# Decoder layer kernel: residual, first read and cross attention in one block; blends of the first write moved; the last stage's units in tile order

### What does this kernel compute?

```python
x = x + attention(layernorm(x))                 # 4-bit weights, 32 heads, 8 kv heads
h = layernorm(x)
# cross-stream block on h, seen as (token, 256 channels, 4 streams)
q_in, k_in, v_in = rat_read(h, W1)              # per-channel mix of 4 streams -> 3 x 256, normalised over 256
q, k, v = q_in @ wq.T, k_in @ wk.T, v_in @ wv.T # 16 heads of 16
o = softmax(mask(rope(q) @ rope(k).T / 4)) @ v
h = rat_write(h, o, ...)                        # softplus / exp gates per token, h*A + out*B
g_in, u_in = rat_read(h, W2)
h = rat_write(h, silu(g_in @ wg.T) * (u_in @ wu.T), ...)
x = x + h
out = x + layernorm(x) @ dequant(qweight, lut4).T + bias   # 4 bit planes, 16-entry table per row
```

### What was edited?

1. `residual_read` and `cross_attention` become one function and one block, `read_attend`. The tables of cosine and sine are transposed and copied in its first two iterations, the v projection of tile i-3 is done inside iteration i, rounds 0 and 1 of the q and k projections (with their rotation and split) in the last two iterations, and v's last tile and rounds 2 and 3 behind them. In TensorE's list the products of a tile now stand ahead of the transposes of the tile before it. PSUM and SBUF are shared between the two parts; the semaphores of the DMAs are cleared at the end.
2. In `write_read` ScalarE's blends stand in front of the copies of each iteration, and 10 of the 16 quarters come in the first half instead of 8.
3. In `write_norm_forward` the 16 units go tile by tile (both halves of one tile, then the next) and not half by half, the transposes and evictions are placed anew, and `copy_z(0)` stands ahead of `exponent(3)` and `soft_exp(1)` in ScalarE's list.

```diff
-            turn(0)
-            for i in range(NT + 2):                  # TensorE, residual_read
+            turn(0)
+            for i in range(NT + 2):                  # TensorE, read_attend
                 if i + 1 < NT:
                     turn(i + 1)
                 if 1 <= i <= NT:
                     pe.wait_ge(done, i)
                     rd.turn_h(pe, i - 1)
-                if i >= 2:
-                    rd.turn_y(pe, i - 2)
-                if 1 <= i <= NT:
                     rd.products(pe, i - 1)
+                if i < 2:
+                    tables(i)
+                if i >= 2:
+                    if i == 2:
+                        pe.wait_ge(tab_done, 4)
+                    rd.turn_y(pe, i - 2, before_last=(lambda v=i - 3: project_v(v)) if i >= 3 else None)
+                if i >= NT:
+                    project(i - NT)
+            project_v(NT - 1)
+            project(2)
+            project(3)
...
+                if i >= 2:                           # VectorE, read_attend
+                    rd.finish(dve, link, i - 2)
+                if i >= NT:
+                    rope(i - NT)
+                if i == NT + 1:
+                    low(0)
...
+                if i < 2:                            # ScalarE, read_attend
+                    tables(i)
+                if i >= 2:
+                    rd.copy_y(act, i - 2)
+                if i >= 3:
+                    copy_v(i - 3)
+                if i >= NT:
+                    high(i - NT)
+            rows(0)
+            copy_v(NT - 1)
+            rows(1)
+            high(2)
+            rows(2)
+            high(3)
...
-TURN_AFTER = {0: 2, 1: 3, 3: 4, 5: 5, 6: 6, 7: 7}
-EVICT_AFTER = {4: (0, 1), 5: (2, 3), 6: (4, 5), 7: (6,)}
+TURN_AFTER = {0: 1, 2: 2, 3: 3, 5: 4, 7: 5, 9: 6, 11: 7}
+EVICT_AFTER = {3: (0,), 4: (1, 2), 5: (3, 4), 6: (5, 6), 7: (7,)}
+W1_QUARTERS = ((0, 2, 5, 6, 7, 8, 9, 10), (10, 12, 13, 14, 15, 16, 16, 16))
 def w1_quarter(b, i):
-    return Q_W1 + (Q_MLP - Q_W1) * (i + 3 * b) // (NT + 6)
+    return Q_W1 + W1_QUARTERS[b][i - b * NT // B]
...
                     if i < NT and i < (b + 1) * half + 1 and not (b and i == half):
                         wr.copy_s(act, i)
+                    for q in range(w1_quarter(b, i), w1_quarter(b, i + 1)):
+                        deq.blend(act, q)
                     if b * half < i <= (b + 1) * half:
                         wr.copy_od(act, i - 1)
...
-                    for q in range(w1_quarter(b, i), w1_quarter(b, i + 1)):
-                        deq.blend(act, q)
...
-        units = [(b * half + i, g) for b in range(B) for g in range(2) for i in range(half)]
+        units = [(i, g) for i in range(NT) for g in range(2)]
...
             turn_z(0)
-            turn_z(1)
-            for u in range(4 * half):
+            for u in range(2 * NT):
                 unit(u)
                 if u in TURN_AFTER:
                     turn_z(TURN_AFTER[u])
...
             root(1)
+            copy_z(0)
             wr.exponent(act, 3)
             wr.soft_exp(act, 1)
-            copy_z(0)
             normalise(1)
```

More of the change, by code:

```diff
@@ L835, in __init__ @@
         self.hT = hT or [sb(f"{name}hT{i}", [P, D])[:] for i in range(2)]
-        self.yn = [sb(f"{name}yn{i}", [P, n_out * XH]) for i in range(2)]
+        self.yn = yn or [sb(f"{name}yn{i}", [P, n_out * XH])[:] for i in range(2)]
         self.st, self.mv = sb(name + "st", [P, NT, n_out, 6]), sb(name + "mv", [P, NT, n_out, 2])
@@ L886, in turn_y @@
                 pe.wait_ge(self.yc, nb * (i - 1) + n1)
+            if b and before_last:
+                before_last()
             for n in range(n0, n1):
@@ L1130, in merge_step, with carver, sb, read_attend @@
     return X_FROM + 3 * e // 2
-def cross_attention(nc, inT, qkvT, swapT, cos_r, sin_r, mask, ident, ident_r, ident_bf, ring, o_all, kept, deq):
+def carver(flat):
+    at = [0]
+    def sb(name, shape, dt=F32):
+        n = int(np.prod(shape[1:]))
+        s = flat[:, at[0]:at[0] + n]
+        at[0] += n
+        if dt != F32:
+            s = s.bitcast(dt)
+        dims = "abcd"[:len(shape) - 1]
+        return s.rearrange(f"p ({' '.join(dims)}) -> p {' '.join(dims)}", **dict(zip(dims, shape[1:])))
+    return sb
+def read_attend(nc, a, acc, ident, ident_bf, ident_r, eps, h, mask, half_mask, ones, deq, loads, early, pos, inv, qkvT, swapT,
+                cos_r, sin_r, rw, rw_src, gam, bet, inT, x1_kept, o_all, kept):
+    x_t = a["x"].rearrange("b (t p) d -> (b t) p d", p=P)
     scale = XHD ** -0.5
@@ L1142, in cross_attention @@
         sb, psum, sem = scope(nc, ctx)
+        with ExitStack() as lease:
+            sbl, _, _ = scope(nc, lease)
+            x1, room = sbl("x1", [P, NT, D]), sbl("r_room", [P, GH * S])
+        ring = [sb(f"x_ring{n}", [P, 2, GH, S], F32R) for n in range(RING)]
+        hq, hk = ([r[:, w] for r in ring] for w in range(2))
+        pT = sb("x_pT", [P, N_S, S])
+        lent = carver(room[:])
+        wide = pT[:].rearrange("p n s -> p (n s)")
+        l_st, l_mv = lent("r_st", [P, NT, 2, 6]), lent("r_mv", [P, NT, 2])
+        l_sd, l_r, l_t = (lent(f"r_{n}", [P, NT]) for n in ("sd", "r", "t"))
+        posf, ang, n_i, n_f, red, wrap = (lent("a_pos", [P, NT]), lent("a_ang", [P, NT, 8]),
+                                          lent("a_ni", [P, NT, 8], I32), lent("a_nf", [P, NT, 8]),
+                                          lent("a_red", [P, 2, NT, 8]), lent("a_wrap", [P, 2, NT, 8]))
+        ang_sin, ang_cos = lent("a_sin", [P, NT, 8]), lent("a_cos", [P, NT, 8])
+        pp = [psum(f"x_pp{i}", [P, S]) for i in range(2)]
+        ps = [psum(f"x_ps{i}", [P, S]) for i in range(2)]
+        both = psum("x_pe", [P, 2, S])
+        pe_ = [both[:, i] for i in range(2)]
+        p_w, p_t = psum("x_pw", [P, S]), psum("x_pt", [P, S])
+        pt = pp
+        rd = Read(nc, ctx, "r1", h, rw, gam, bet, 3, ident, eps, half_mask, inT, ps, [both], [p_w, p_t],
+                  hT=[wide[:, n * D:(n + 1) * D] for n in range(2)], lent=lent,
+                  yn=[wide[:, 2 * D + n * 3 * XH:2 * D + (n + 1) * 3 * XH] for n in range(2)])
+        loaded = [sem(f"r_loaded{i}") for i in range(NT)]
+        chain, turned, added, var_ready, sd_ready, done, moved = (sem(f"r_{n}") for n in (
+            "chain", "turned", "added", "var", "sd", "done", "moved"))
+        made, shaped, angles_in, rw_in, consts_in, ready, trig = (sem(f"a_{n}") for n in (
+            "made", "shaped", "in", "rw", "consts", "ready", "trig"))
+        masked, swapped, spread_done = (sem(f"a_{n}") for n in ("masked", "swapped", "spread"))
         cosT, sinT = sb("x_cosT", [P, TOK]), sb("x_sinT", [P, TOK])
-        last = sb("x_ring", [P, 2, GH, S], F32R)
-        hq = [r[:, 0] for r in ring] + [last[:, 0]]
-        hk = [r[:, 1] for r in ring] + [last[:, 1]]
         sel = sb("x_sel", [P, GH])
@@ L1159, in cross_attention @@
         rt = sb("x_rt", [P, QT, GH])
-        ps = [psum(f"x_ps{i}", [P, S]) for i in range(2)]
-        pe_ = [psum(f"x_pe{i}", [P, S]) for i in range(2)]
-        pp = [psum(f"x_pp{i}", [P, S]) for i in range(2)]
-        p_w, p_t = psum("x_pw", [P, S]), psum("x_pt", [P, S])
-        (ones, sel_made, picked_rows, zeroed, ms_zero, tab_turned, tab_done, proj, prod1, prod2, y_done, hi_done, lo_done,
+        (aug, sel_made, picked_rows, zeroed, ms_zero, tab_turned, tab_done, proj, prod1, prod2, y_done, hi_done, lo_done,
          v_proj, v_done, s_done, m_done, ms_hi, ms_done, max_turned, max_done, e_done, exp_done, pv_done, ot_done,
@@ L1168, in cross_attention @@
             "vproj", "v", "s", "m", "msh", "msd", "maxt", "max", "e", "exp", "pv", "ot", "outt", "rt", "o"))
+        cast = sem("x_cast")
         stored = [sem(f"x_stored{r}") for r in range(len(ROUNDS))]
-        loaded = [sem(f"x_loaded{g}") for g in range(NG)]
+        fed = [sem(f"x_loaded{g}") for g in range(NG)]
+        ctx.callback(lambda: retire(nc, stored + fed))
         block = ctx.enter_context(nc.Block())
@@ L1174, in group @@
             return g // (NG // B), g % (NG // B)
-        def v_out(i):
-            h = i // 2 % 2
-            return (p_w, p_t)[i % 2][:, h * XH:(h + 1) * XH]
+        v_out = p_t[:, XH:2 * XH]
         def q_rows(g):
-            return hq[g % RING][:]
+            return hq[g % RING]
         def k_rows(g):
-            return hk[g % RING][:]
+            return hk[g % RING]
         @block.sync
         def _(sp):
+            for dst, src in early:
+                sp.dma_start(dst, src).then_inc(angles_in, 16)
+            sp.dma_start(rw[:], rw_src).then_inc(rw_in, 16)
+            for i in range(NT):
+                sp.dma_start(x1[:, i, :], x_t[i]).then_inc(loaded[i], 16)
+            for dst, src in loads:
+                sp.dma_start(dst, src).then_inc(consts_in, 16)
+            for i in range(NT):
+                sp.wait_ge(added, 2 * i + 2)
+                sp.dma_start(x1_kept[:, i, :], x1[:, i, :]).then_inc(moved, 16)
             def store(r):
```

(187 more changed lines are left out.)

213 lines of the change are left out of this document (44 added, 169 removed).

### What did one profiled run look like?

How to read it: one execution, slowest core, us unless ns; L and a number is a source line. 1 busy time by engine, 2 the same in 40 slices (tenths; PEclk the granted TensorE clock), 3 DMA queues, 4 the chain that set the end, 5 groups by cost and what they waited for, 6 DMA issues and landing times. The chain is left out here.

```text
span 1828.9 us, 21013 instructions
## 1 busy us (share of the span) xinstructions
PE 1602.4 (88%) x6880; PEld 1062.5 (58%) x6880; DVE 1357.6 (74%) x2078; ACT 912.7 (50%) x1682; POOL 577.6 (32%) x463
## 2 busy tenths in 40 slices
PE   4799999999999999999999898667999657888799
PEld 3466666666666666666666665465555336445444
DVE  7788888887788788788788775773677588568961
ACT  3354454555554544544555443234368666557620
POOL 2346445455455454554554443102110100000000
PEclk9999999999999999999999999677989755899899
DMA  4001111111111110110100100412443200010111
GB/s 179 23 24 58 35 37 45 35 47 35 35 47 35 35 58 24 50 43 24 58 24 24 47 12 23 169 47 50 101 84 45 89 1 0 1 35 12 47 63 40
DMA packets 30963, 84.20 MB, mean 46 GB/s; under 512 B 6006, under 2 KB 7304, under 8 KB 30600
## 3 DMA queue, kind: packets, MB, share of 16 engines
q1 hardware_dynamic: 30856, 82.87, 15.3%
HBM read 70.27 MB, written 12.58 MB: 45 GB/s over the span
## 5 line engine op out<-in xcount | busy, mean ns | idle before, releaser
L518 DVE SCALAR_TENSOR_TENSOR acc<-pj,sc_o,acc 128x1024 f32<-128x1024 f32 x232 | 293.9, 1280 | 89.3 <-PE pj L649 86.0
L518 DVE SCALAR_TENSOR_TENSOR q_acc<-pj,sc_q,q_acc 128x1024 f32<-128x1024 f32 x224 | 286.5, 1279 | 34.0 <-PE pj L649 28.6
L628 POOL TENSOR_TENSOR prob<-prob,inv_total 128x512 f32<-128x512 f32 (+3 forms) x256 | 189.6, 745 | 385.2 <-DVE inv_total L560 385.2
L649 PE MATMUL pj<-ctx_hi,w_o 128*128 128x512 f32 x528 | 237.1, 449 | 25.6 <-ACT spare L407 12.2
L649 PE MATMUL pj<-zT_hi,w_q 128*128 128x512 f32 x512 | 224.9, 439 | 4.4 <-PEq L81 3.1
L649 PE MATMUL pj<-ctx_lo,w_o 128*128 128x512 f32 x528 | 207.8, 393 | 0.0
L461 ACT ACTIVATE prob<-ps,low_max 128x512 f32<-128x512 f32 (+3 forms) x256 | 134.2, 527 | 144.4 <-DVE low_max L553 144.3
L649 PE MATMUL pj<-zT_lo,w_q 128*128 128x512 f32 x512 | 203.3, 397 | 0.0
L703 PE MATMUL ps<-kT,qT 128*128 128x512 f32 (+3 forms) x512 | 186.7, 447 | 10.4 <-ACT prob L461 10.3
L727 PE MATMUL pv<-probT,v 128*128 128x512 f32 (+3 forms) x512 | 169.4, 433 | 0.0
L649 PEld LDWEIGHTS pj<-ctx_hi,w_o 128*128 128x128 f32 x528 | 99.0, 188 | 110.6 <-DVE acc L518 43.1
(11 more groups left out here) (330 smaller groups left out, 3104.2 us busy)
## 6 DMA issues: line engine op xcount, KB each, us to landing
raw_o<-in_w_o SPq DMA_DIRECT2D x33, 512.0 KB, 3.6
raw_q<-in_w_q SPq DMA_DIRECT2D x32, 512.0 KB, 3.6
x_ring<-qk_kept SPq DMA_DIRECT2D x64, 128.0 KB, 4.4
ln_x<-in_x SPq DMA_DIRECT2D x8, 512.0 KB, 7.4
raw_kv<-in_w_k SPq DMA_DIRECT2D x8, 512.0 KB, 3.5
raw_kv<-in_w_v SPq DMA_DIRECT2D x8, 512.0 KB, 4.5
x<-in_x SPq DMA_DIRECT2D x8, 512.0 KB, 7.0
x_kept<-x SPq DMA_DIRECT2D x8, 512.0 KB, 2.9
```

The lines of the kernel that those rows point to most:

```text
L518: dve.scalar_tensor_tensor(out=dst, in0=pj[slot][:], scalar=scale, in1=dst, op0=ALU.mult, op1=ALU.add).then_inc(evac_v, 1)
L628: pool.tensor_tensor(prob[:, k % PROBS, 0:w], prob[:, k % PROBS, 0:w], inv_total[:, n:n + 1].to_broadcast([P, w]), ALU.mult).then_inc(norm ...
L649: ins = pe.matmul(pj[slot][:, b * S:(b + 1) * S], lhs, part[:, b * S:(b + 1) * S], start=n == 0, stop=n == 1)
```

### How long did it take before?

| | |
|---|---|
| median of 3 runs | 1828.81 us (1828.51 to 1830.58) |
| the profiled execution, its span | 1830.57 us, 1828.9 us |
| TensorE busy | 1602.4 us (88%) |
| VectorE busy | 1357.6 us (74%) |
| ScalarE busy | 912.7 us (50%) |
| GpSimd busy | 577.6 us (32%) |

### What did the forecast say?

The prediction took the end to be bound by the last normalised tiles, then TensorE's units, with three stretches each handing on its gain. 10 + 6 + 7 less about 1 is 22 us, giving 1807 us, range 1795 to 1821.

### Did it help?

Faster: a run takes 1.0% less time than it did.

The changed kernel took 1810.42 us (median of 4 runs, 1808.36 to 1814.53) against 1829.15 us before (4 runs): 18.7 us less, a ratio of 0.9899 with a 95% interval of 0.9886 to 0.9911. The profiled execution took 1809.05 us with a span of 1807.3 us. The profiled execution before took 1830.57 us, so the two traces differ by 21.5 us, 2.8 us more than the medians: a lead read from them carries that much of the scatter between executions. Busy time hardly moved (TensorE 1594.4 us, VectorE 1357.9 us, ScalarE 909.9 us): the same work waits less.

The account below looks back on a forecast made before the run.

Parts of the forecast that it names:

- the last stage: Last stage: in tile order TensorE stays busy from unit 0, which starts about 1697.5 us; end near 1816, 10 us less.
- the first write: First write: with blends earlier VectorE's 6.87 us idle time goes; softplus sum starts 6 to 7 us sooner, 6 counted.
- the joint block: Read and start of attention: 3 us for the stage plus 4 us before the first scores, less about 1 us.
- the read: Read and attention: products ahead of transposes take up to 1.2 us per tile off VectorE's 2.24 us wait; 3 us counted.
- the path to the first scores: Before the first score matmul at 1284.03 us: tables and v leave the path, the DRAM round trip remains; 4 us.
- clearing semaphores: Cost set against the gains: about 1 us taken off the sum.
- The delay of ScalarE's exponents: Last stage: later exponents wait for later transposes, some 6 us of delay on VectorE, hidden by the backlog of units.
- The doubt: Read: TensorE at its low clock also has v's projection to do, about 10.7 us per tile against a 10.1 us period.
- the prediction's way to a slower kernel: Read and last stage: TensorE limits read tiles, rotation delays statistics, late exponents starve the end; 1838 us, slower chance 0.04.
- third term: Read and path to the first scores: 3 us and 4 us sooner, less about 1 us for clearing semaphores.

### Why was the prediction right, and where its parts were off?

The forecast was 1807 us, between 1795 and 1821 us, from three terms: 10 us in the last stage, 6 us in the first write, and 6 us in the joint block (3 us in the read, 4 us on the path to the first scores, less 1 us for clearing semaphores). Measured were 1810.42 us against 1829.15 us. The main cause of the 18.7 us are the two reordered lists, not the joint block that is most of the diff: with the last stage's new lists alone (units in tile order, one copy moved) the kernel was 8.4 us faster, with ScalarE's blends of the first write moved alone 8.2 us, and with the joint block alone 0.5 us, which is no measurable difference (2.9 us faster to 2.0 us slower). The three add up to 17.1 us; the 1.6 us that are missing are within what the runs scatter.

- **The last stage, 10 us forecast, 8.4 us measured: right in kind, a little large.** The step was that in tile order TensorE has two units (13.7 us) to do for each tile, so that it stays busy once unit 0 runs (it does, but for one wait of 1.4 to 1.6 us), and that unit 0 can start near 1697.5 us if the copy of tile 0 goes ahead of an exponent and a softplus. With this part alone unit 0 started at 1697.31 us, the last unit ended at 1816.70 us (1816 us forecast) and the kernel took 1820.86 us against 1829.23 us. With the tile order but the copy at its old place it took 1825.84 us against 1829.43 us: 3.6 us are the order's (with the new places of transposes and evictions), and about 4.8 us are the copy's place in the new order. The prediction had one wait wrong: it let unit 0 wait for the copy of tile 0 in the kernel before, but that copy was done at 1701.83 us, and what held unit 0 until 1704.77 us were the transposes of tile 1, ahead of it in TensorE's list, which waited 7.74 us for their normalised tile. The new order takes them out of the way, and only then does the copy's place count; so its list says, since the copy moved alone in the old order was not run.
- **The delay of ScalarE's exponents, said to be hidden behind the backlog of units: nearly right.** The copy of tile 2 waited 5.57 us for its transposes, and two exponents were late by it. From unit 0 to the end TensorE then waits once, 1.57 us at 1746.42 us, for a copy of ScalarE that stands behind a wait for VectorE; that much was not hidden.
- **The first write, 6 to 7 us forecast and 6 us counted: right in kind, a little small.** The reason given was VectorE's 6.87 us of idle time for blends and the four last blends behind all copies. With the blends alone the time from the last delivered group to the softplus sum fell from 53.2 to 44.3 us, and the kernel was 8.2 us faster. The forecast was sized by the largest wait; all of VectorE's waits for blends there fell from 19.2 to 10.6 us.
- **The read, 3 us forecast: undersized.** The doubt was that TensorE at its low clock would become the limit of a tile with v's projection in its list. It did not: VectorE's waits for the products of the first seven tiles fell from 16.2 to 6.9 us in all, and the last tile of h came 7.0 us sooner. The low clock that the doubt took for granted rose as well: from 1215 to 1225 us the granted clock was 1.00 against 0.67 before. How much of the 7.0 us is the clock's and how much the order's was not run apart.
- **The path to the first scores, 4 us: right** (4.6 us), although, as the prediction's way to a slower kernel feared, the first rotation stands ahead of the last tile's statistics and leaves TensorE 5.41 us idle.
- **What the joint block is worth at the end, 6 us: wrong.** The step that failed is that the lead of the first scores was carried through the attention unchanged, with only 1 us taken off for clearing semaphores. Of 11.6 us, 6.3 us were gone at the last group of heads. The scores start at the low clock: 0.60 behind the first maximum against 1.00 before, and 0.85 against 1.00 in the next stretch. At 0.60 the 47 matmuls to the first copy of the maxima take 15.3 us and not 12.1 us, at 0.85 the next 89 take 22.1 us and not 19.0 us; the rest of the attention takes 109.5 us in both. Two joint-block kernels with matmuls added ahead of the scores confirm it at both levels: where the clock was whole for the first stretch it took 12.0 us, where it was not 15.7 us. With the joint block alone the attention gave back 8.2 of 11.6 us. The clearing of the semaphores, forecast at about 1 us, comes with 1.4 us: VectorE's gap at the barrier grew from 0.32 to 1.69 us.
- **Why the clock falls there is open.** The Trainium skill, page "TensorE: Matmul & The Clock Gate", Part 1, says that the throttled state is the default and that activity releases it. The trace agrees as far as the fall follows a stretch in which TensorE idled 5.41 and 6.27 us; but with those two gaps filled with matmuls, down to 1.1 us each, the clock fell all the same, 4.4 us into the scores (0.67 in the first stretch), and with the filling twice as long it held for the first stretch and fell to 0.78 in the second. The page also gives the clock's two states as 1.2 and 2.4 GHz; a row's 0.60 is then a mean over both, and its 0.50 between 1272 and 1282 us is the lower one.

So the total was right because the two larger gains were forecast by the right mechanism, and in part by luck. The last stage was 1.6 us too large and the first write 2.2 us too small, which nearly cancel. Inside the third term a lead forecast 4.6 us too small (7 us against 11.6 us at the first scores) was offset by a give-back of 6.3 us that had no term at all. The price of 1838 us for the way to a slower kernel had no sum behind it, and its three parts did not come to a slower kernel: TensorE did not become the limit of the read, the rotation ahead of the last tile's statistics left TensorE idle but the first scores still came 11.6 us sooner, and the late exponents cost one wait of 1.57 us.

### What carries over to other kernels?

When the last stage is a row of equal products behind a slower producer, order them so that each arrival releases more work than the time to the next one; then the end is close to the start of the first product plus their sum, and bringing forward the one copy that lets the first product start moves the end with it (4.8 us for the place of one line). First read from the list what the first product really waits for: here, by TensorE's list, the copy could count only once the transposes of another tile no longer stood ahead of it. Joining two blocks moves the start of the second one, but here over half of what was won was lost because TensorE entered it at the low clock: read the granted clock in the windows behind the junction before the lead is counted. Time each part of a large change by itself: here most of the diff was worth 0.5 us by itself, within the scatter, and some thirty changed lines 16.6 us.

### What did the runs show of the hardware that was not expected?

- The same 47 matmuls in the same order took 12.03 to 12.06 us or 15.28 to 15.69 us by the granted clock alone (1.00, 0.60, 0.67).
- Filling TensorE's idle time with matmuls ahead of the scores moved the low clock to a later place, but did not remove it. With the long filling the first stretch rose from 0.60 to 1.00 and the second fell from 0.85 to 0.78; with the short one they were 0.67 and 0.78. The two stretches together took 31.0 us before, 37.4 us in the changed kernel, 35.5 us with the long filling and 39.3 us with the short one.
- An fp32 matmul of 128x512 is recorded as two of about 0.43 us each: 10 of them in the kernel are x20 and 8.75 us, 5 are x10 and 4.45 us.
- With 16 semaphores of DMAs cleared in a block of their own behind the joint block, VectorE's gap at the barrier was 1.4 us longer: 1.69 or 1.70 us in all four kernels with the joint block, 0.32 us in the four without it. The clears and the added block were not run apart.
